# A state-space decoder layer: the step sizes projected as rows and turned by TensorE, and the running sums in four matmuls

### What does this kernel compute?

```python
zxbcdt = jnp.einsum('btd,pd->btp', x, W_in)          # x: layer-normalised, D_IN_PROJ = 2192
z   = zxbcdt[..., :D_INNER]                           # 1024
xBC = zxbcdt[..., D_INNER:D_INNER + CONV_DIM]         # 1152, then a causal conv of 4 taps and silu
dt  = jax.nn.softplus(zxbcdt[..., D_INNER + CONV_DIM:] + dt_bias)   # 16 heads
A   = -jnp.exp(A_log)
dA  = jnp.exp(dt * A)
...
def step(h, inp):
    dA_t, dt_t, B_t, x_t, C_t = inp
    h = h * dA_t[:, :, None, None] + jnp.einsum('bh,bn,bhp->bhpn', dt_t, B_t, x_t)
    y_t = jnp.einsum('bhpn,bn->bhp', h, C_t)
    return (h, y_t)
```

### What was edited?

The step sizes of round 0 are projected with the weights as the stationary side and the normalised tokens as the moving one: 8 matmuls of 256 columns in place of 16 of 32 or 16 columns, into 32 partitions (16 high, 16 low) of 256 tokens. ScalarE copies these 32 rows to SBUF. A new function `turn_dt`, put on TensorE in step 1 between the products and round 1, waits for that copy and multiplies each half of the tokens with a constant 32 x 16 matrix of two stacked unit matrices: this turns the rows into columns and adds the two halves. VectorE's addition of the halves is gone (12 counted operations, not 13). Along with this the first part of `dt` moves from step 0 to step 1 on VectorE, the Exp from step 0 to step 1 and the Ln from step 1 to step 2 on ScalarE, the first convolution goes ahead of the second part of `dt`, and the next convolution ahead of the third. GpSimd sets the constant once at the start. The running sums use the mask with its ones to the right as one 256-wide operand, and both halves as one 32-wide operand, in four matmuls.

```diff
...
         dtw = sb("dtw", [P, KD, 2 * NH], F32R)
-        dtraw = sb("dtraw", [P, TT, 2 * NH])
+        dtrows = sb("dtrows", [2 * NH, SEQ])
+        add_parts = sb("add_parts", [2 * NH, NH])
...
+            nc.gpsimd.memset(add_parts[:], 0.0).then_inc(parts_set, 1)
+            for i in range(2):
+                pool.wait_ge(parts_set, i + 1)
+                nc.gpsimd.affine_select(out=add_parts[:], in_=add_parts[:], compare_op=ALU.not_equal, fill=1.0, base=-i * NH,
+                                        pattern=[[-1, NH]], channel_multiplier=1).then_inc(parts_set, 1)
...
                 if r == 0:
-                    wait_for(act, dt_step, DTS * n)
-                    nc.scalar.copy(dtraw[:].rearrange("p t h -> p (t h)"), ring[0][:, SEQ:SEQ + 2 * TT * NH])
+                    wait_for(act, dt_turned, n)
+                    nc.scalar.copy(dtrows[:], ring[0][0:2 * NH, SEQ:2 * SEQ])
                     first_taps(n, 0, par)
...
                         if k == 0:
                             take(m, 0, v)
-                            dt_exp(m)
...
                         if k == 1:
-                            dt_log(m)
+                            dt_exp(m)
                             take(m, 1, v)
                         if k == 2:
+                            dt_log(m)
                             conv_silu(m, v, CT - 1)
                             take(m, 2, v)
...
                 if step == 0:
-                    dve.wait_ge(taken, ROUNDS * n + 1)
-                    nc.vector.tensor_tensor(s(0).rearrange("p (t h) -> p t h", t=TT), dtraw[:, :, 0:NH], dtraw[:, :, NH:2 * NH],
-                                            ALU.add).then_inc(dt_step, 1)
+                    dve.wait_ge(dt_turned, n + 1)
+                    nc.vector.tensor_tensor(s(1), tp[0][:, 0:TT * NH], flat(dtb), ALU.add).then_inc(dt_step, 1)
                     dve.wait_ge(dt_step, base)
-                    nc.vector.tensor_tensor(s(1), s(0), flat(dtb), ALU.add).then_inc(dt_step, 1)
-                    dve.wait_ge(dt_step, base + 1)
                     nc.vector.scalar_tensor_tensor(s(2), s(1), -1.0, s(1), ALU.mult, ALU.min).then_inc(dt_step, 1)
...
                     if ahead:
-                        if k == 0:
+                        if k == 1:
                             dt(m, 0)
-                        if k == 1:
+                            conv(m, v, 0, (CT - 1,))
                             dt(m, 1)
-                            conv(m, v, 0, (CT - 1,))
                         if k == 2:
+                            conv(m, v, 1, (0, 1))
                             dt(m, 2)
-                            conv(m, v, 1, (0, 1))
...
                     project(bank[:, 0:SEQ], BC0, P)
-                    for t in range(TT):
-                        at = SEQ + 2 * NH * t
-                        for k in range(KD):
-                            both = lambda: nc.tensor.matmul(bank[:, at:at + 2 * NH], xn_hi[:, k, t * P:(t + 1) * P], dtw[:, k, :],
-                                                            start=k == 0, stop=k == KD - 1)
-                            high = lambda: nc.tensor.matmul(bank[:, at:at + NH], xn_lo[:, k, t * P:(t + 1) * P], dtw[:, k, 0:NH],
-                                                            start=False, stop=False)
-                            for part in ((high, both) if k == KD - 1 else (both, high)):
-                                mm = part()
+                    for k in range(KD):
+                        both = lambda: nc.tensor.matmul(bank[0:2 * NH, SEQ:2 * SEQ], dtw[:, k, :], xn_hi[:, k, :],
+                                                        start=k == 0, stop=k == KD - 1)
+                        high = lambda: nc.tensor.matmul(bank[0:NH, SEQ:2 * SEQ], dtw[:, k, 0:NH], xn_lo[:, k, :],
+                                                        start=False, stop=False)
+                        for part in ((high, both) if k == KD - 1 else (both, high)):
+                            mm = part()
...
+            def turn_dt(n):
+
+                pe.wait_ge(taken, ROUNDS * n + 1)
+                if isinstance(n, int) and n == 0:
+                    pe.wait_ge(parts_set, 3)
+                pe.wait_ge(lo_ready, TT * n + TT)
+                for t in range(TT):
+                    mm = nc.tensor.matmul(tp[0][:, t * NH:(t + 1) * NH], dtrows[:, t * P:(t + 1) * P], add_parts[:], start=True, stop=True)
+                mm.then_inc(dt_turned, 1)
+
             def running_sums(n):
 
                 pe.wait_ge(dt_step, DTS * n + DTS)
-                upper = causal[:, 0:P]
                 da = lambda t: dts[:, 11, t * NH:(t + 1) * NH]
-                nc.tensor.matmul(tp[0][0:NH, 0:P], da(0), upper, start=True, stop=True)
-                nc.tensor.matmul(tp[0][0:NH, P:SEQ], da(0), ones[:], start=True, stop=False)
-                nc.tensor.matmul(tp[0][0:NH, P:SEQ], da(1), upper, start=False, stop=True)
-                nc.tensor.matmul(tp[0][:, SEQ:SEQ + NH], upper, da(0), start=True, stop=True)
-                nc.tensor.matmul(tp[0][:, SEQ + NH:SEQ + 2 * NH], ones[:], da(0), start=True, stop=False)
-                nc.tensor.matmul(tp[0][:, SEQ + NH:SEQ + 2 * NH], upper, da(1), start=False, stop=True).then_inc(cum_mm, 1)
+                nc.tensor.matmul(tp[0][0:NH, 0:SEQ], da(0), causal[:, 0:SEQ], start=True, stop=False)
+                nc.tensor.matmul(tp[0][0:NH, P:SEQ], da(1), causal[:, 0:P], start=False, stop=True)
+                nc.tensor.matmul(tp[0][:, SEQ:SEQ + 2 * NH], causal[:, 0:P], dts[:, 11, :], start=True, stop=False)
+                nc.tensor.matmul(tp[0][:, SEQ + NH:SEQ + 2 * NH], ones[:], da(0), start=False, stop=True).then_inc(cum_mm, 1)
...
                     if ahead:
+                        if k == 1:
+                            turn_dt(m)
                         if k == 4:
                             masked(m)
```

More of the change, by code:

```diff
@@ L232, in mamba @@
         dt_step = sem("dt_step")
+        dt_turned = sem("dt_turned")
+        parts_set = sem("parts_set")
         dt_act = sem("dt_act")
@@ L267, in mamba @@
         TAPS = CT * (DCONV - 1)
-        DTS = 13
+        DTS = 12
         TURNS = 2 * TT
@@ L463, in dt_exp @@
             def dt_exp(n):
-                act.wait_ge(dt_step, DTS * n + 3)
+                act.wait_ge(dt_step, DTS * n + 2)
                 nc.scalar.activation(dts[:, 3, :], dts[:, 2, :], ACT.Exp).then_inc(dt_act, 1)
             def dt_log(n):
-                act.wait_ge(dt_step, DTS * n + 4)
+                act.wait_ge(dt_step, DTS * n + 3)
                 nc.scalar.activation(dts[:, 5, :], dts[:, 4, :], ACT.Ln).then_inc(dt_act, 1)
@@ L637, in dt @@
                     nc.vector.tensor_scalar(s(4), s(3), 1.0, None, ALU.add).then_inc(dt_step, 1)
+                    dve.wait_ge(dt_step, base + 2)
+                    nc.vector.tensor_scalar(s(6), s(4), 1.0, None, ALU.is_equal).then_inc(dt_step, 1)
                     dve.wait_ge(dt_step, base + 3)
-                    nc.vector.tensor_scalar(s(6), s(4), 1.0, None, ALU.is_equal).then_inc(dt_step, 1)
+                    nc.vector.scalar_tensor_tensor(s(7), s(4), -1.0, s(6), ALU.add, ALU.add).then_inc(dt_step, 1)
                     dve.wait_ge(dt_step, base + 4)
-                    nc.vector.scalar_tensor_tensor(s(7), s(4), -1.0, s(6), ALU.add, ALU.add).then_inc(dt_step, 1)
-                    dve.wait_ge(dt_step, base + 5)
                     nc.vector.reciprocal(s(8), s(7)).then_inc(dt_step, 1)
@@ L646, in dt @@
                     nc.vector.tensor_tensor(s(9), s(5), s(6), ALU.add).then_inc(dt_step, 1)
+                    dve.wait_ge(dt_step, base + 6)
+                    nc.vector.tensor_tensor(s(9), s(9), s(3), ALU.mult).then_inc(dt_step, 1)
                     dve.wait_ge(dt_step, base + 7)
-                    nc.vector.tensor_tensor(s(9), s(9), s(3), ALU.mult).then_inc(dt_step, 1)
+                    nc.vector.tensor_tensor(s(9), s(9), s(8), ALU.mult).then_inc(dt_step, 1)
                     dve.wait_ge(dt_step, base + 8)
-                    nc.vector.tensor_tensor(s(9), s(9), s(8), ALU.mult).then_inc(dt_step, 1)
-                    dve.wait_ge(dt_step, base + 9)
                     wait_for(dve, xdt_ready, TURNS * n)
                     nc.vector.scalar_tensor_tensor(s(10), s(1), 0.0, s(9), ALU.max, ALU.add).then_inc(dt_step, 1)
+                    dve.wait_ge(dt_step, base + 9)
+                    nc.vector.tensor_tensor(s(11), s(10), flat(nega), ALU.mult).then_inc(dt_step, 1)
                     dve.wait_ge(dt_step, base + 10)
-                    nc.vector.tensor_tensor(s(11), s(10), flat(nega), ALU.mult).then_inc(dt_step, 1)
-                    dve.wait_ge(dt_step, base + 11)
                     wait_for(dve, cum_mm, n)
```

### What did one profiled run look like?

One profiled execution on the slowest core, in us unless ns is written; L12 is line 12 of the kernel. 1 busy time (PEld: TensorE's weight loads), 2 busy tenths in 40 slices (PEclk: granted clock), 3 DMA queues, 4 the chain that ended last, 5 costly groups with the idle time before them and its releaser, 6 DMA issues. The chain is left out here.

```text
span 1756.7 us, 30384 instructions
## 1 busy us (share of the span) xinstructions
PE 1532.1 (87%) x8720; PEld 1117.2 (64%) x8721; DVE 1164.3 (66%) x2321; ACT 896.7 (51%) x2052; POOL 916.0 (52%) x1101
## 2 busy tenths in 40 slices
PE   4699999999999999999955988999998838999983
PEld 4688887887888878888733555666665636444431
DVE  4788877789777788777735899888996673000000
ACT  3666776666767666776714433554334351322221
POOL 0144344444444444444445888787877216566653
PEclk9899999999999999999967999999999855999997
DMA  5222212222222222122235221222333184444442
GB/s 181 85 99 99 93 57 97 98 99 92 87 79 97 99 98 92 57 96 98 87 104 178 51 55 46 69 69 73 88 99 108 54 250 179 72 75 77 77 78 42
DMA packets 104505, 164.01 MB, mean 93 GB/s; under 512 B 30208, under 2 KB 56832, under 8 KB 104128
## 3 DMA queue, kind: packets, MB, share of 16 engines
q1 hardware_dynamic: 86224, 126.39, 22.2%
q0 software_dynamic: 9376, 19.55, 6.4%
q10 hardware_dynamic: 8784, 16.78, 2.6%
HBM read 125.91 MB, written 35.74 MB: 92 GB/s over the span
## 5 line engine op out<-in xcount | busy, mean ns | idle before, releaser
L1414 PE MATMUL conv_whole<-kv,toep 128*128 128x512 f32 x640 | 350.7, 630 | 24.1 <-DVE prods L1300 24.1
L819 PE MATMUL ring<-xn_hi,win_hi 128*128 128x256 f32 x1088 | 322.1, 296 | 3.3 <-DVE xn_lo L605 2.6
L819 PE MATMUL ring<-xn_lo,win_hi 128*128 128x256 f32 x1088 | 308.4, 283 | 0.0
L819 PE MATMUL ring<-xn_hi,win_lo 128*128 128x256 f32 x1088 | 308.0, 283 | 0.0
L377 POOL TENSOR_TENSOR yz<-ysum,zs 128x256 f32<-128x256 f32 x128 | 100.8, 787 | 312.4 <-DVE ysum L712 312.4
L618 DVE SCALAR_TENSOR_TENSOR xc<-xraw,convw,xc 128x256 f32<-128x256 f32 x384 | 235.8, 679 | 0.0
L1416 PEld LDWEIGHTS conv_half<-kv,toep 128*128 128x128 f32 x640 | 123.8, 194 | 157.9 <-issue 157.9
L819 PEld LDWEIGHTS ring<-xn_hi,win_hi 128*128 128x128 f32 x1088 | 207.7, 191 | 20.1 <-issue 13.8
L819 PEld LDWEIGHTS ring<-xn_lo,win_hi 128*128 128x128 f32 x1088 | 208.5, 192 | 0.7
L819 PEld LDWEIGHTS ring<-xn_hi,win_lo 128*128 128x128 f32 x1088 | 207.5, 191 | 0.0
L487 ACT ACTIVATE mix<-mix,cum_neg 128x256 f32<-128x256 f32 (+1 forms) x512 | 183.7, 442 | 2.4 <-POOL mix L398 2.0
(11 more groups left out here) (254 smaller groups left out, 3341.0 us busy)
## 6 DMA issues: line engine op xcount, KB each, us to landing
mix<-sums SPq DMA_DIRECT2D x64, 768.0 KB, 5.8
xt<-in_x SPq DMA_DIRECT2D x16, 512.0 KB, 3.6
xr<-in_x SPq DMA_DIRECT2D x16, 512.0 KB, 3.6
x<-xr SPq DMA_DIRECT2D x16, 512.0 KB, 2.8
ke<-in_ctx SPq DMA_DIRECT2D x32, 256.0 KB, 4.1
toep<-padded SPq DMA_DIRECT2D x32, 256.0 KB, 3.8
xn<-xn_b ACTq DMA_DIRECT2D x32, 256.0 KB, 2.0
out<-x SPq DMA_DIRECT2D x32, 256.0 KB, 3.6
```

Of the source, the lines that this page charges most:

```text
L819: mm = nc.tensor.matmul(out, l[a], r[b], start=i == 0, stop=i == len(pairs) - 1)
L1414: nc.tensor.matmul(yw[lb][:], toep[:, u, (lb - mb) * P:(lb - mb + 1) * P], kv[:, u, mb, 0:WB], start=mb == 0, stop=mb == lb)
```

### What were the times without the change?

| what | before |
|---|---|
| time, median of 3 | 1758.73 us (1758.65 to 1758.78) |
| time of the profiled execution | 1758.42 us |
| its span | 1756.7 us |
| TensorE matmul busy, whole span | 1532.1 us (87%) |
| VectorE busy, whole span | 1164.3 us (66%) |
| ScalarE busy, whole span | 896.7 us (51%) |
| GpSimd busy, whole span | 916.0 us (52%) |
| stretch 300 to 450 us: TensorE / VectorE / ScalarE / GpSimd busy | 142.66 / 120.94 / 101.03 / 68.37 us of 150 |
| stretch 300 to 450 us: granted TensorE clock | 1.00 |

### What did the forecast say?

The prediction took VectorE, which had work throughout, to bound the rows, with TensorE's delay absorbed; 0.2 to 0.4 us a row in 15 rows, about 4 us, gave 1758.7 - 4 = 1755 us, range 1744 to 1774.

### What happened to the run time?

Run time went up by 0.51%.

The changed kernel takes 1768.09 us (median of 5, 1767.01 to 1770.48), the kernel before, beside it, 1758.78 us (1758.65 to 1760.62). The ratio is 1.0051 with a 95% interval of 1.0038 to 1.0064: about 9 us slower. On another chip, against 14 executions of the kernel before, the same change gave 1.0040 (1.0027 to 1.0054). The profiled execution took 1767.01 us, and its span is 1765.3 us, 8.6 us more than the profiled span before.

What follows compares the result with a forecast made beforehand.

Steps and rivals of the forecast that it cites:

- round 1 would start some 2.5 us later: TensorE, each Mamba row: round 1, begun at 401.71, would start near 404.2, behind ScalarE's copies of round 0 and the turning.
- the two waits which TensorE has later in the row: TensorE's waits for ScalarE, about 1.1 us each, 2.2 us a row, would take up the rest of round 1's delay.
- the rival that the prediction named: Both later waits move along with TensorE's delay: about 2 us a row, about 1789 us; slower by over 0.2% got 0.28.
- 15 rows would all absorb the delay: TensorE: in 15 rows the running sums' 0.4 us and the later waits' 2.2 us would take up round 1's delay.
- VectorE would gain 0.2 to 0.4 us a row, 4 us in all: VectorE, 15 rows: one 0.18 us addition goes and ScalarE halts less; 0.2 to 0.4 us a row, about 4 us.
- the clock would hold: TensorE's matmuls in the rows: not stated in the prediction, which gives no size for a slower clock.
- The shorter running sums: TensorE, each row: two of six running sums go, estimated at 0.4 us.
- nothing outside the rows would change: Code outside the Mamba rows: the prediction counted no gain or loss there.

### Why the prediction had the wrong sign

The prediction was 1755 us, a little faster; measured were 1768.09 us against 1758.78. That this lies inside the stated range, up to 1774 us, is no merit of its reasoning. The main cause is the wait that TensorE was given in each row ahead of round 1 of the projection, for ScalarE's copy of round 0: 2.0 us a row (26.4 us in 13 rows), with the granted clock at 0.50 for some 3.4 us behind it in 8 of those rows. With the turning of the step sizes moved behind round 1, out of this wait, and all else as changed, the ratio to the kernel before was 1.0014, where the changed kernel has 1.0051 (1.0040 on another chip); with the wait filled with matmuls whose results nobody reads it was 1.0021; with the wait alone put into the kernel before it was 1.0024. Each ratio is against the kernel before on the same chip. A wait that is moved is not gone, however: with the turning behind round 1, TensorE waits up to 2.0 us for the running sums instead, and when the Ln was moved forward as well, the ratio was 1.0040 again, with falls behind that wait at five places. Point by point, where "the twelve middle rows" are the third to the fourteenth of 16:

- That round 1 would start some 2.5 us later, and that the two waits which TensorE has later in the row (for ScalarE, ahead of the turning of x) would shrink for it, was right: the new wait measures 2.0 us and the matmuls that turn the step sizes 0.6, and the two old waits fell from 28.3 to 4.9 us in all. So the rival that the prediction named, that those waits move along and cost 30 us, is not what made the kernel slower.
- That 15 rows would all absorb the delay is the first step that failed. The last row with a next one to project has no such wait in the kernel before; TensorE is busy for all of its 49.69 us, and it took 52.84. The sum of rows fits: 2.0 of wait, 0.6 of turning and 1.7 for the clock, less 0.8 for the shorter projection of the step sizes (1.0 us, was 1.8) and 0.2 for the sums, is 3.3; measured +3.15. With the turning behind round 1 the same row took 50.72.
- That VectorE would gain 0.2 to 0.4 us a row, 4 us in all, is the second, and it gave the forecast its sign. The addition that went took 0.18 us. But the Ln with its table load now stands ahead of ScalarE's copy of round 2, which the prediction saw and gave no price, and VectorE waits 0.2 us a row for that copy. With the wait of TensorE filled, so that the clock held, the twelve middle rows were still 2.25 us longer than before (643.10 against 640.85); with the Ln moved to an idle stretch of ScalarE as well, they came to 640.97, no shorter than before. VectorE's own list did not get shorter: in that last kernel it was busy for 521.55 us of these rows, 519.70 before the change, with the convolution of B and C at its new place at 28.6 us, 20.6 before.
- That the clock would hold was never stated, only used: the matmuls behind the wait were costed at full speed, and it fell to 0.50, the 1.2 GHz level. With the Ln moved and the wait left as it is, the twelve middle rows took 642.24 us; with the Ln moved and the wait filled, 640.97, though round 1 started just as late. So it seems that two limits of about the same size held the middle rows, VectorE's late copy and TensorE's slow matmuls behind the wait, and that removing either alone left them at 642 to 643 us. The first is shown with the clock held (643.10 and 640.97); the size of the second is not certain, as the changed kernel itself took 642.83 us in one profile and 645.19 in another. When the wait alone was put into the old kernel, where it is 1.2 us, these rows absorbed it, with five falls among them (640.02 us).
- The shorter running sums were estimated at 0.4 us a row; put alone into the kernel before, they give 0.23 us and no time (ratio 0.9999): the two later waits grew from 28.3 to 31.0 us.
- That nothing outside the rows would change is open. In the profiled execution 3.3 of the 8.6 us lie behind the Mamba block, in code that is the same. The lag to the kernel before grows by 3.1 us at one place, where the granted clock of the changed kernel was 0.50 for 6.8 us and that of the kernel before did not fall. VectorE's reductions in the changed kernel and then in the kernel before:

```profile
1265.67 2.57 DVE L1328 TENSOR_REDUCE ot<-prods 128x128 f32<-128x1408 f32 x1
...
1281.74 2.62 DVE L1328 TENSOR_REDUCE ot<-prods 128x128 f32<-128x1408 f32 x1
```

```profile
1259.81 2.62 DVE L1317 TENSOR_REDUCE ot<-prods 128x128 f32<-128x1408 f32 x1
...
1272.79 2.63 DVE L1317 TENSOR_REDUCE ot<-prods 128x128 f32<-128x1408 f32 x1
```

The lag is 1265.67 - 1259.81 = 5.9 us at the first pair and 1281.74 - 1272.79 = 8.95 us at the second. Windows of the changed kernel between them (length, busy time of TensorE, its weight loads, VectorE, ScalarE, GpSimd, then the granted clock, DMA share and GB/s):

```profile
1263.00:1267.00 4.00, 3.54 (x6) 1.94 (x7) 3.97 (x8) 0.00 (x0) 3.92 (x4) 0.50 0.07 18
1267.00:1271.00 4.00, 4.00 (x16) 2.43 (x15) 2.22 (x4) 0.10 (x1) 1.89 (x3) 0.66 0.02 4
```

In ten profiles this part took 852.2 to 852.4 us four times and 854.7 to 856.4 six times, among them once with only the running sums changed, which did not slow the kernel. Whether a later start makes such falls there more likely, or chance does, was not settled.

In the changed kernel the granted clock was 0.50 behind the new wait in 8 of 13 rows, where the wait was 1.9 to 2.6 us long. The Trainium skill, "TensorE: Matmul & The Clock Gate", section "HAM oscillation — how this bites in real kernels", describes a kernel whose matmul bursts each stand behind a wait for a DMA of about 3 to 5 us, so that every burst starts cold, at half rate. The trace agrees in the half rate behind a wait, but here shorter waits did it, and not all of them: 2.06 us ahead of 403.88 had no fall behind it. Two profiles of the changed kernel had falls in the rows at 8 and at 9 places, six of them the same. The Trainium skill, "TensorE: Matmul & The Clock Gate", section "What's actually happening", says that the number of slow matmuls at a kernel's start differs from run to run of the same kernel. Here it differs within the rows too. A table load ahead of the Ln took 1.28 us. The Trainium skill, "ScalarE: Activation LUTs", section "What ACT_TABLE_LOAD costs", gives about 1283 ns for a load and adds a drain of about 1380 ns. The trace agrees on the load, but the drain does not show: the Ln starts 0.02 us behind the end of its load and the next load 0.02 us behind the end of the Ln, and the measurement decides.

### What carries over to other kernels?

Before an operation of a busy engine is made to wait for another engine in the middle of its list, ask which rows or iterations have slack behind it: here the last row with a next one to project had none and paid the whole wait, 3.15 us, while twelve middle rows together lost 2.0. A wait on TensorE can cost more than its length, since matmuls behind it may run at half the clock, as here for some 3.4 us; look at the granted clock in windows of a microsecond. Where two engines hold a loop almost equally, an experiment that relieves one alone may show little: relieve both, and look where the wait went.

### What did the runs show that had not been expected?

Falls of the clock followed waits of TensorE as short as 0.5 to 1.6 us when the wait alone was put ahead of round 1, while the 26 waits of 0.6 to 1.3 us of the kernel before (150 to 900 us), ahead of the turning of x, had none behind them. In the kernel with the turning moved and the Ln earlier, a wait of 2.03 us ahead of the sums had a fall behind it in some rows and none in another. Why was not settled. Executions of one unchanged kernel lay within 2 us of each other on the first chip (1758.65 to 1760.62) and spread over 10 us on another (1755.4 to 1765.87). There the executions over 1761 us had a mean granted clock of 0.938 to 0.942, the others 0.941 to 0.946.
